# Weight loads between the row transposes on SyncE's queue, first row tiles on GpSimd's, D and bias replicated by DMA

### What does this kernel compute?

```python
xn = _layernorm(x, axis=-1)                  # x: 8 x 4096 x 2048, float32
state = xn @ W_b_rank @ W_b_state            # 2048 -> 64 -> 256
state = _apply_butterfly(state, A_factors)   # 8 levels of 2x2 factors
s = state @ W_c_rank @ W_c_model + D_vec * xn
# 2048 x 2048 layer: weights and activations rounded to 8 bits
w_scale = clip(max|weight| per row, 1e-08) / 127
x_scale = max(max|xn| per row / 127, 1e-12)
y = (round(xn / x_scale) @ round(weight / w_scale).T) * x_scale * w_scale + bias
out = x + s * silu(y)
```

### Which lines change?

The 16 weight loads move from GpSimd's instruction stream to SyncE's: 8 ahead of the first transpose, 4 between the first and the second, 4 behind it; the wait of each load stays. Row tiles 0 to 3 are now loaded by GpSimd, 0 and 1 first of all, 2 and 3 behind the second `power`, and have semaphores of their own. D and bias are read once for each of the 128 partitions by a transfer that writes all of the tile; the two sets of matmuls with ones and the two evictions go, with the ones they used. The first use of D and of the bias by VectorE now waits for those transfers. The remaining hunks renumber counts. The core of the diff:

```diff
@@ -155,12 +155,20 @@
                 sync.dma_start_transpose(out=xT[:, c % NX, :, :],
                                          in_=v16[:, c % 2, :]).then_inc(x_tr[c % NX], 16)
 
-            uload(0)
-            uload(1)
+            def wload(oc):
+                if oc >= NS:
+                    sync.wait_ge(a_wq, oc - NS + 1)
+                sync.dma_start(out=stg[oc % NS][:],
+                               in_=wff_h[oc * 128:(oc + 1) * 128, :]).then_inc(w_ld[oc % NS], 16)
+
+            for oc in range(8):
+                wload(oc)
             transpose(0)
+            for oc in range(8, 12):
+                wload(oc)
             transpose(1)
-            uload(2)
-            uload(3)
+            for oc in range(12, NT):
+                wload(oc)
             for c in range(C):
                 if c + 4 < C:
                     if c == 0:
...
@@ -202,7 +210,10 @@
                                   func=ACT.Identity).then_inc(a_we, 1)
 
             def moments(c):
-                scalar.wait_ge(u_ld[c % NU], ring(c, NU))
+                if c < 4:
+                    scalar.wait_ge(u0_ld[c], 16)
+                else:
+                    scalar.wait_ge(u_ld[c % NU], ring(c - 4, NU))
                 if c >= 1:
                     scalar.wait_ge(d_qm, c)
                 if c >= SR:
...
@@ -242,11 +253,9 @@
                                   func=ACT.Silu).then_inc(a_silu, 1)
 
             evict(1, arep[:], ffnps[0:64, 0:32])
-            evict(2, drep[:], zps[:])
-            evict(3, brep[:], ffnps[:])
-            evict(4, wbsT[:], ffnps[:, 0:128].rearrange("p (a b) -> p a b", a=2))
-            evict(5, wsm[:], ffnps[0:64, 512:576])
-            scalar.wait_ge(d_cst, 7)
+            evict(2, wbsT[:], ffnps[:, 0:128].rearrange("p (a b) -> p a b", a=2))
+            evict(3, wsm[:], ffnps[0:64, 512:576])
+            scalar.wait_ge(d_cst, 6)
             for oc in range(NT):
                 if oc == 1:
                     moments(0)
...
@@ -372,6 +380,7 @@
             def yhalf(c, h):
                 vector.wait_ge(p_ffn, 2 * c + h + 1)
                 if c == 0:
+                    vector.wait_ge(row_ld, 32)
                     vector.wait_ge(a_wq, NT)
                 vector.scalar_tensor_tensor(out=y16[:, c % 2, h * 1024:(h + 1) * 1024],
                                             in0=ffnps[:, h * 1024:(h + 1) * 1024],
...
@@ -381,6 +390,8 @@
 
             def ssum(c):
                 vector.wait_ge(a_xn, c + 1)
+                if c == 0:
+                    vector.wait_ge(row_ld, 32)
                 vector.tensor_mul(out=xn[:, c % 2, :], in0=xn[:, c % 2, :],
                                   in1=drep[:]).then_inc(d_t, 1)
                 vector.wait_ge(d_t, c + 1)
...
@@ -436,28 +447,16 @@
         def _(tensor):
 
             tensor.wait_ge(ab_ld, 16)
-            tensor.wait_ge(d_cst, 7)
+            tensor.wait_ge(d_cst, 6)
             tensor.matmul(ffnps[0:64, 0:32], ones32[0:1, 0:64], abuf[:],
                           start=True, stop=True).then_inc(p_pre, 1)
-            tensor.wait_ge(row_ld, 32)
-            for og in range(4):
-                mm = tensor.matmul(zps[:, og * 512:(og + 1) * 512], ones16[:],
-                                   drep[0:1, og * 512:(og + 1) * 512], start=True, stop=True)
-                if og == 3:
-                    mm.then_inc(p_pre, 1)
+
+            tensor.wait_ge(d_bf, 32)
             tensor.wait_ge(a_pre, 1)
-            for og in range(4):
-                mm = tensor.matmul(ffnps[:, og * 512:(og + 1) * 512], ones16[:],
-                                   brep[0:1, og * 512:(og + 1) * 512], start=True, stop=True)
-                if og == 3:
-                    mm.then_inc(p_pre, 1)
-
-            tensor.wait_ge(d_bf, 32)
-            tensor.wait_ge(a_pre, 3)
             tensor.transpose(ffnps[0:128, 0:64], wbsA[:, 0:128], ident[0:64, 0:64])
             tensor.transpose(ffnps[0:128, 64:128], wbsA[:, 128:256],
                              ident[0:64, 0:64]).then_inc(p_pre, 1)
-            tensor.wait_ge(a_pre, 4)
+            tensor.wait_ge(a_pre, 2)
             tensor.matmul(ffnps[0:64, 512:576], wbsT[:, 0, :], wcrS[:, 0, :],
                           start=True, stop=False)
             tensor.matmul(ffnps[0:64, 512:576], wbsT[:, 1, :], wcrS[:, 1, :],
...
@@ -554,22 +553,17 @@
             gpsimd.iota(ident[:], pattern=[[1, 128]], base=0, channel_multiplier=-1,
                         allow_small_or_imprecise_dtypes=True).then_inc(g_iota, 1)
 
-            def wload(oc):
-                if oc >= NS:
-                    gpsimd.wait_ge(a_wq, oc - NS + 1)
-                gpsimd.dma_start(out=stg[oc % NS][:],
-                                 in_=wff_h[oc * 128:(oc + 1) * 128, :]).then_inc(w_ld[oc % NS], 16)
-
-            wload(0)
-            wload(1)
-            gpsimd.dma_start(out=drep[0:1, :], in_=dv_h.rearrange("(a b) -> a b", a=1)
-                             ).then_inc(row_ld, 16)
-            gpsimd.dma_start(out=brep[0:1, :], in_=bias_h.rearrange("(a b) -> a b", a=1)
-                             ).then_inc(row_ld, 16)
+            def first_uload(c):
+                gpsimd.dma_start(out=ub[c][:], in_=u_h[c * 128:(c + 1) * 128, :]).then_inc(u0_ld[c], 16)
+
+            first_uload(0)
+            first_uload(1)
             gpsimd.dma_start(out=wcm16[0:64, :], in_=wcm_h).then_inc(wcm_ld, 16)
             gpsimd.dma_start(out=wcm16[64:128, :], in_=wcm_h).then_inc(wcm_ld, 16)
-            wload(2)
-            wload(3)
+            gpsimd.dma_start(out=drep[:], in_=dv_h.rearrange("(a b) -> a b", a=1).broadcast_to([128, D])
+                             ).then_inc(row_ld, 16)
+            gpsimd.dma_start(out=brep[:], in_=bias_h.rearrange("(a b) -> a b", a=1).broadcast_to([128, D])
+                             ).then_inc(row_ld, 16)
 
             def power(c):
                 gpsimd.wait_ge(d_sm, 4 * c + 2)
...
@@ -581,13 +575,11 @@
                 gpsimd.dma_start(out=out_h[c * 128:(c + 1) * 128, :],
                                  in_=ub[c % NU][:]).then_inc(o_st[c % NU], 16)
 
-            gpsimd.wait_ge(d_cst, 7)
-            for oc in range(NS, NT):
-                wload(oc)
-                if oc == 5:
-                    power(0)
-                if oc == 9:
-                    power(1)
+            gpsimd.wait_ge(d_cst, 6)
+            power(0)
+            power(1)
+            first_uload(2)
+            first_uload(3)
             for c in range(C):
                 if c >= 1:
                     store(c - 1)
```

More of the change, by code:

```diff
@@ L74, in build @@
         ones32 = sb("ones32", [128, 128])
-        ones16 = sb("ones16", [1, 128], F16)
         ident = sb("ident", [128, 128])
@@ L101, in build @@
         w_ld = [sem(f"w_ld{i}") for i in range(NS)]
+        u0_ld = [sem(f"u0_ld{i}") for i in range(4)]
         u_ld = [sem(f"u_ld{i}") for i in range(NU)]
@@ L260, in _ @@
                         if k % 2 == 0:
-                            evict(6 + k, wbrT[:], ffnps[0:64, 0:512].rearrange(
+                            evict(4 + k, wbrT[:], ffnps[0:64, 0:512].rearrange(
                                 "p (a b) -> p a b", a=4))
@@ L264, in _ @@
                             t = 4 * (k // 2)
-                            evict(6 + k, wbr2[:, t:t + 4, :], ffnps[:, 512:768].rearrange(
+                            evict(4 + k, wbr2[:, t:t + 4, :], ffnps[:, 512:768].rearrange(
                                 "p (a b) -> p a b", a=4))
@@ L285, in _ @@
             vector.memset(ones32[:], 1.0).then_inc(d_cst, 1)
-            vector.memset(ones16[:], 1.0).then_inc(d_cst, 1)
             vector.memset(cst[:, 0:1], M16).then_inc(d_cst, 1)
@@ L290, in _ @@
                                         op=ALU.is_equal).then_inc(d_cst, 1)
-            vector.wait_ge(d_cst, 5)
+            vector.wait_ge(d_cst, 4)
             vector.tensor_copy(out=ident16[:], in_=ident[:]).then_inc(d_cst, 1)
@@ L517, in _ @@
                         tensor.wait_ge(wbr_ld, 16)
-                        tensor.wait_ge(a_pre, 5)
+                        tensor.wait_ge(a_pre, 3)
                     for t in range(4):
@@ L524, in _ @@
                 else:
-                    tensor.wait_ge(a_pre, 6 + 2 * r)
+                    tensor.wait_ge(a_pre, 4 + 2 * r)
                     for t in range(4):
@@ L530, in _ @@
                             mm.then_inc(p_pre, 1)
-            tensor.wait_ge(a_pre, 13)
+            tensor.wait_ge(a_pre, 11)
             z2(0)
```

### What does the profiler show before the change?

One profiled execution on the slowest core, in us unless ns is written; L12 is line 12 of the kernel. 1 busy time (PEld: TensorE's weight loads), 2 busy tenths in 40 slices (PEclk: granted clock), 3 DMA queues, 4 the chain that ended last, 5 costly groups with the idle time before them and its releaser, 6 DMA issues.

```text
span 622.2 us, 8623 instructions; the slowest of 8 cores (619.2 to 622.2 us)
## 1 busy us (share of the span) xinstructions
PE 539.9 (87%) x3008; PEld 263.6 (42%) x3008; DVE 489.3 (79%) x534; ACT 376.7 (61%) x334; POOL 63.1 (10%) x89
## 2 busy tenths in 40 slices
PE   0327384599999999999999999999999999999990
PEld 0126353444444444444444444444444444444440
DVE  0677887678888888888888888888888888888653
ACT  0277667766666666666666666666666666666321
POOL 3011110001111111111111111111111111101000
PEclk9985567699999999999999999999999999999996
DMA  8838596146556565556556565555555555533411
GB/s 233 249 135 166 190 282 241 68 89 172 174 173 172 170 170 170 169 170 170 170 169 171 170 183 173 175 176 173 177 174 173 177 172 176 170 101 103 102 67 69
DMA packets 80764, 102.41 MB, mean 165 GB/s; under 512 B 70290, under 2 KB 70354, under 8 KB 70482
## 3 DMA queue, kind: packets, MB, share of 16 engines
q1 hardware_dynamic: 71168, 50.34, 32.7%
q0 software_dynamic: 7136, 50.87, 22.6%
q10 hardware_dynamic: 2418, 0.66, 0.5%
HBM read 52.05 MB, written 33.55 MB: 138 GB/s over the span
## 4 chain that ended last, share of the span: by engine, by line
PE 83%; DVE 8%; DMA 3%; issue 3%; ACT 2%; DVEq 0%; ACTq 0%; POOLq 0%
PE ffnps L506 72%; PE zps L495 4%; DVE wstat L318 4%; PE zps L484 3%; DMA wcrS<-Wcr 3%; PE tps L472 2%; DVE stats L340 1%; DVE wq L329 1%; DVE wT L335 1%; PE ffnps L527 1%; DVE ub L397 0%; ACT zs L235 0%; ACT wq L195 0%; ACT wT L200 0%; DVE wbsB L309 0%
## 5 line engine op out<-in xcount | busy, mean ns | idle before, releaser
L506 PE MATMUL ffnps<-wT,xT 128*128 128x512 f16 x2048 | 456.4, 381 | 0.0
L506 PEld LDWEIGHTS ffnps<-wT,xT 128*128 128x128 f16 x2048 | 199.1, 98 | 239.6 <-issue 5.1
L235 ACT ACTIVATE zs<-zps,stats 128x1024 f16<-128x1024 f32 x64 | 67.8, 1111 | 165.8 <-PE zps L495 165.8
L376 DVE SCALAR_TENSOR_TENSOR y<-ffnps,stats,brep 128x1024 f16<-128x1024 f32 x64 | 82.0, 1281 | 21.3 <-PE ffnps L506 21.2
L340 DVE TENSOR_REDUCE stats<-q 128x1 f32<-128x2048 f32 x32 | 72.9, 2277 | 8.9 <-ACT q L213 8.9
L397 DVE TENSOR_TENSOR ub<-zs,ub 128x2048 f32<-128x2048 f16 x32 | 73.4, 2293 | 3.7 <-DVE zs L394 0.5
L241 ACT ACTIVATE y<-y 128x2048 f16<-128x2048 f16 x32 | 61.1, 1908 | 11.7 <-DVE y L376 11.7
L213 ACT ACTIVATE q<-ub,stats 128x2048 f32<-128x2048 f32 x32 | 64.2, 2005 | 3.0
L220 ACT ACTIVATE xn<-v,stats 128x2048 f16<-128x2048 f16 x32 | 63.6, 1987 | 0.0
L210 ACT ACTIVATE q<-ub 128x2048 f32<-128x2048 f32 x32 | 61.1, 1909 | 0.1
L472 PE MATMUL tps<-ident,wq 128*128 128x128 f16 x256 | 28.1, 298 | 36.9 <-DVE wq L329 36.7
(11 more groups left out here) (64 smaller groups left out, 204.2 us busy)
## 6 DMA issues: line engine op xcount, KB each, us to landing
ub<-u SPq DMA_DIRECT2D x32, 1024.0 KB, 7.1
out<-ub POOLq DMA_DIRECT2D x32, 1024.0 KB, 4.2
stg<-Wff POOLq DMA_DIRECT2D x16, 1024.0 KB, 10.5
wbrS<-Wbr ACTq DMA_DIRECT2D x1, 512.0 KB, 26.8
wcm<-Wcm POOLq DMA_DIRECT2D x2, 256.0 KB, 17.9
xT<-v SPq DMA_TRANSPOSE x32, 4.5
wbsA<-Wbs ACTq DMA_DIRECT2D x1, 64.0 KB, 11.8
wcrS<-Wcr ACTq DMA_DIRECT2D x1, 64.0 KB, 18.1
```

The lines of the kernel that those rows point to most:

```text
L235: scalar.activation(out=zs[:, c % 2, h * 1024:(h + 1) * 1024], in_=zps[:, h * 1024:(h + 1) * 1024], func=ACT.Identity, scale=st(c, XS)).th ...
L376: vector.scalar_tensor_tensor(out=y16[:, c % 2, h * 1024:(h + 1) * 1024], in0=ffnps[:, h * 1024:(h + 1) * 1024], scalar=st(c, XS), in1=bre ...
L506: mm = tensor.matmul(ffnps[:, og * 512:(og + 1) * 512], xT[:, c % NX, t, :], wT[:, t, og * 512:(og + 1) * 512], start=(t == 0), stop=(t == ...
```

### How fast was the old version?

| what | before |
|---|---|
| time, median of 3 (range) | 623.61 us (623.17 to 624.56) |
| profiled execution, its own time | 623.77 us |
| profiled execution, span of the slowest core | 622.2 us (cores 619.2 to 622.2) |
| TensorE matmul busy | 539.9 us, 87% of the span |
| VectorE busy | 489.3 us, 79% |
| ScalarE busy | 376.7 us, 61% |
| GpSimd busy | 63.1 us, 10% |
| weight tile, issue to landing, median of 16 | 10.5 us |
| DMA transpose, issue to landing, median of 32 | 4.5 us |

### What happened to the run time?

The edit cost 0.91% of the run time.

The changed kernel takes 629.27 us, median of 4 runs (628.87 to 630.87), against 623.8 us before (623.17 to 624.56): a ratio of 1.0091, 95% interval 1.0077 to 1.0104. The change makes the kernel slower by 5.5 us. The profiled execution took 630.87 us; the span of its slowest core, core 0, is 629.2 us. The rows of before are from core 7, its slowest.

A forecast was written before the change was run, and what follows sets the result against it. TensorE's row-loop matmuls plus a preparation stage of about 118 us set the time. Zero saving from the removed broadcast and 2 us from Wcr's later landing gave 625.6 us, 2 us above before, range 619 to 632 us.

The forecast's parts named there:

- the row loop would not move: TensorE's matmuls in the row loop: left alone by the diff; only the preparation stage of about 118 us can move.
- the matmuls with ones and the evictions of D and bias were off the chain: Preparation stage: the removed broadcast is off the chain, its evictions over before the butterfly ends; saving zero.
- Wcr is what moves: Start of preparation: Wcr's small packets share the engines for longer, so it lands 1 to 5 us later; 2 us taken.
- only after the two row tiles on SyncE's queue (median 10.2 us): Start of preparation: Wbs lands 11.8 us after its issue, only after SyncE's two row tiles (median 10.2 us).
- the weight loads behind the transposes would just hold: Load 12, behind the second transpose: lands at 95.1 us, ahead of the maximum at 96.97 us; otherwise some 3 us late.
- a larger share for ScalarE's queue could land Wcr with Wbs: Strongest way to a faster kernel: Wcr lands at 13.4 us instead of 20.3 us, 6.9 us sooner, giving 617 us.

### Why was the prediction right, and which term was too small?

The main cause of the loss is the later landing of Wcr, a matrix of 64 KB in 256-byte rows. It takes 24.2 us from issue to landing in the mean of the eight cores instead of 17.9 us, because SyncE's queue now holds four tiles of 1 MB at the start instead of two, and the queues with work move packets in nearly equal numbers: from 16 to 20 us ScalarE's queue, which carries Wcr, moved 90 packets beside 83 and 88 of the two other queues, where before it moved 240 beside 240 of GpSimd's alone, which were partly small too. VectorE's butterfly reads not Wcr but Wbs, the 64 KB matrix ahead of it, and yet waits for one semaphore that counts both, and all of the preparation stage follows: with four row tiles put ahead in SyncE's queue of the kernel before, and nothing else changed, the kernel took 628.8 us; with two of the weight tiles of the changed kernel held back until Wcr had landed, it took 624.5 us; with VectorE freed of the wait for Wcr, and the transfers left alone, it took 620.5 us.

The forecast was 625.6 us with a range of 619 to 632 us. That range reached from a gain to a loss of more than the measured one, and slower by over 0.2% had a chance of 0.45, so the direction was close to an even bet; what the forecast had right is the wait that moved, and not its size.

- That the row loop would not move, and only the stage ahead of it could: right. From the start of the second row tile's first matmuls to the end of the span the eight cores took 498.7 us in the mean, against 499.5 us before; the stage itself ended 6.5 us later (127.5 us against 121.0 us). Why the loop gave 0.8 us back was not pursued.
- That the matmuls with ones and the evictions of D and bias were off the chain, so that taking them out saves nothing: right. With that part of the change alone the kernel did not get faster but took 625.1 us, 1.3 us more than before, and Wcr took 1.1 us more.
- That Wcr is what moves, because its small packets share the engines for longer: the right mechanism, and the step that was mis-sized. The prediction said "Wcr lands 1 to 5 us later; I take 2 us". It was 6.4 us in the mean and 7.4 us between the two slowest cores. The 2 us was taken by eye; the packets of the kernel before pointed to more. From 8 to 12 us, with three queues busy, ScalarE's queue moved 68 packets, 17 in a microsecond; from 16 to 20 us, beside GpSimd's queue alone, 60. By 12 us it had moved 85 (2, 15 and 68 in three stretches of 4 us), and Wbs and Wcr need 64 and 256. At 17 in a microsecond the 235 that were left take 14 us, which would put Wcr at 26 us; it landed at 26.4 us in the mean (2.2 us and 24.2 us). That the two agree so closely is luck: in the changed kernel the queue moved about 23 in a microsecond from 12 to 24 us (274 packets), and 456 packets had gone by when Wcr landed on the slowest core, 482 in the kernel before, since Wbr's follow in the same queue. Why Wcr lands only some microseconds after 320 packets have gone by is open.
- That Wbs, ahead of Wcr in its queue, lands "only after the two row tiles on SyncE's queue (median 10.2 us)": a wrong reading. The two row tiles took 6.9 and 13.6 us, so the second landed at about 15.1 us, after Wbs at 13.4 us. The queues were sharing the engines all along, and Wcr's last stretch ran after SyncE's queue was empty; that stretch is what the four tiles took away.
- That the weight loads behind the transposes would just hold: right. The load of tile 12 went out behind the second transpose and landed at 99.7 us, and its maximum began at 104.8 us; 5 us were left, more than the 1.9 us that the prediction saw, because the load took 7.3 us and not 10.5 us. That VectorE's chain came 7.8 us later gave no more room: the load went out 7.8 us later too, at 92.4 us instead of the 84.6 us that the prediction had.
- That a larger share for ScalarE's queue could land Wcr with Wbs and give 617 us: this did not happen. Wbs landed as before, and Wcr fell behind. The nearest thing that ran is the changed kernel with the butterfly waiting for Wbs alone: the first maximum started at 23.1 us instead of the 29.1 us of the kernel before, but of these 6.0 us only 3.5 us reached the time (620.5 us against 624.0 us on that chip), and the chain of waits then ran through Wbr, for which TensorE waited 12.0 us. That 6.9 us in Wcr's landing would give 6.9 us in the time is not shown.

### What carries over to other kernels?

Before moving bulk loads to another queue, look for a small transfer that the first computation waits for, and count the packets that will take turns with it: with many 256-byte rows on one queue, each further queue that holds 8 KB rows adds about one of them to every turn (ScalarE's queue moved 181 packets in 4 us beside GpSimd's queue alone, with two weight tiles held back, and 90 beside GpSimd's and SyncE's). Such a count gives the direction and a rough size, not the landing to a microsecond. Hold the bulk loads that nobody needs yet until the small ones have landed, and let an engine wait for no more than it reads: one wait for Wbs instead of for Wbs and Wcr was worth 8.8 us here, more than the 5.5 us that the change cost.

### What did the runs show of the hardware?

- While several queues hold work, the share of a queue goes by packets and not by bytes: from 16 to 20 us of the changed kernel 90 packets of ScalarE's queue moved 0.02 MB beside 83 of SyncE's with 0.61 MB.
- It does so again later: with VectorE freed of the wait for Wcr, the load of weight tile 4 goes out sooner, at 30.7 us on the slowest core. From 33 to 35 us ScalarE's queue moved 653 packets of Wbr beside 14 of SyncE's and 59 of GpSimd's; from 35 to 37 us, with tile 4 under way, it moved 71 beside 74 of SyncE's. Wbr, 512 KB in 256-byte rows, took 41.5 us to land there instead of 33.0 us on the slowest core of the changed kernel, and TensorE waited 12.0 us for it. That tile 4 is all of the delay no run isolates.
- The two transposes of the preparation stage landed 7.8 and 10.1 us after their issue in the changed kernel, against 15.9 and 16.8 us before, when weight tiles moved on another queue at the same time. No run isolates the cause.
- VectorE's first maximum moved by 6.8 us in the mean, 0.4 us more than Wcr did. On the slowest core the butterfly of the changed kernel has a gap of 0.48 us that waits for nothing the profile shows. This stays open.
